# A two-layer block on one core: head unrolled, weight folding moved, lora products and first gather reordered, end halved, unread TensorE products in the head

### What does this kernel compute?

```python
x = L0_attn_x                                   # (4, 1024, 128) f32: 32 tiles of 128 tokens
xn = _layernorm(x)
s = _L0_attn_ref(xn, WQ, WK, WV)                # causal attention, a score of exactly 0 is masked too
g = _silu(_L0_ffn_ref(xn, router_w, expert_fc, expert_proj))   # top-1 of 8 experts, relu squared
x = x + s * g
xn = _layernorm(x)
s = _L1_attn_ref(xn, ...)                       # 16 heads x 4 points sampled from a row of 14 values, W_out, W_proj
g = _silu(_L1_ffn_ref(xn, wi, bi, wo, bo, lora_A, lora_B, gate_w, gate_b))
# shared FFN 128 -> 512 -> 128, for each of 2 chosen experts with its rank-16 lora, gated
x = x + s * g
```

### What does the change do?

SP now issues the layer-1 weights and the experts' second weights after all of x has landed; ScalarE's queue issued them at the start. The head is unrolled: VectorE has the moments of two groups under way ahead of the one it normalises, writes the normalised rows straight to `xn_tok`, and ScalarE's copies to `xn_tok` and `xnT_stage` are gone. The first queries and scores stand between the groups of the head. The folding of the layer-1 weights moves to attention of batch 3 (TensorE and ScalarE at p = 4, the bias rows of VectorE in `first_points`), and the routing is spread over batch 0's attention, with the ranks at p = 3. After the experts, the first two groups of rows are loaded one by one, and GpSimd's first steps are reordered. In each chunk VectorE makes the lora products before `outputs` of the chunk before. The last chunk's feed-forward output, sampled output, result and store are split into two halves. TensorE computes 23 products of a tile of ones that nobody reads, into a spare bank, before and after the first turn.

```diff
+            block1 = [(w_value_sb[:, :], w_value), (w_point_sb[:, :], w_point), (w_outT_sb[:, :], w_outT),
+                      (w_proj_sb[:, :], w_proj), (loraA_sb[:, :], loraA_T), (wiT_sb[:, :], wiT),
+                      (loraB_sb[:, :], loraB_T), (woT_sb[:, :, :], woT), (cols[:, :], col_w), (rows[:, :], row_w)]
+            assert len(block1) == N_BLOCK1
+            for dst, src in block1:
+                sp.dma_start(dst, src).then_inc(block1_w_loaded, 16)
+            sp.dma_start(projT_sb[:, :], projT).then_inc(moe_w_loaded, 16)
...
-            for c in range(GROUPS):
+            def load_g(c):
                 sp.dma_start(g_tok[:, GROUP * c:GROUP * c + GROUP, :],
                              g_dram[GROUP * c * P:GROUP * (c + 1) * P, :].rearrange("(i p) d -> p i d", p=P)).then_inc(g_gathered[c], 16)
-            for c in range(GROUPS):
+            def g_landed(c):
                 sp.wait_ge(g_gathered[c], 16)
                 sp.sem_inc(g_ready, 1)
-            with sp.Fori(0, BATCH) as b:
+            for c in range(2):
+                load_g(c)
+                g_landed(c)
...
+            for c in range(2, GROUPS):
+                load_g(c)
+            for c in range(2, GROUPS):
+                g_landed(c)
+            def store(b, k):
+                sp.wait_ge(out_ready, 2 * b + k + 1)
+                sp.dma_start(out_rows[bass.ds(2 * b + k, 1)].rearrange("c p i d -> p (c i) d"), result[k]).then_inc(out_stored[k], 16)
...
+            for half in range(2):
+                sp.wait_ge(out_ready, GROUPS + half)
+                sp.dma_start(out_rows[GROUPS - 1, :, 2 * half:2 * half + 2, :], result[1][:, 2 * half:2 * half + 2, :]).then_inc(out_stored[1], 16)
...
+            mixed(0)
+            gated(1)
+            deviation(GROUPS)
+            mix_x(1)
+            deviation(GROUPS + 1)
...
-            mixed(0)
-            deviation(GROUPS)
-            mixed(1)
-            deviation(GROUPS + 1)
...
-            def xnT_out(g, u):
-                act.wait_ge(xn_ready, g + 1)
-                act.activation(xn_tok[:, bass.ts(g, GROUP), 0:D], xn_stage[u][:, :, :], ACT.Copy).then_inc(xn_kept, 1)
-                act.wait_ge(xn_turned, 2 + g + 1)
-                act.activation(xnT_stage[u][:, :], bank[u], ACT.Copy).then_inc(xnT_staged, 1)
-                act.activation(xnT[:, bass.ts(g, GROUP * P)], bank[u], ACT.Copy).then_inc(xnT_ready, 1)
...
+            def xnT_out(g):
+                act.wait_ge(xn_turned, g + 1)
+                act.activation(xnT[:, bass.ts(g, GROUP * P)], bank[6 + g % 2], ACT.Copy).then_inc(xnT_ready, 1)
...
-            xnT_out(0, 0)
-            with act.Fori(0, GROUPS // 2 - 1) as i:
-                for u in range(2):
-                    xnT_out(2 * i + u + 1, 1 - u)
-                    values_out(2 * i + u, u)
-            xnT_out(GROUPS - 1, 1)
-            values_out(GROUPS - 2, 0)
-            q_out(0, 0)
-            values_out(GROUPS - 1, 1)
-
-            act.wait_ge(lmax_ready, 1)
-            act.activation(lg[:, :, :], lg[:, :, :], ACT.Exp).then_inc(lexp_ready, 1)
-
+            xnT_out(0)
+            for g in range(GROUPS):
+                if g + 1 < GROUPS:
+                    xnT_out(g + 1)
+                values_out(g)
+                if g == 2:
+                    q_out(0, 0)
+                if g == 4:
+                    score_out(0, 0)
+                    q_out(1, 1)
+                if g == 5:
+                    score_out(1, 1)
+                    q_out(2, 2)
...
-            folds_out()
...
-            attention(ATT1, False, {5: lambda: xT_out(0, 0)})
+            attention(ATT1, False, {4: folds_out, 5: lambda: xT_out(0, 0)})
...
+            def keep_running(turns):
+                for _ in range(turns):
+                    pe.matmul(bank[3], idle_rows[:, 0:P], idle_rows[:, :], start=True, stop=True)
+            pe.wait_ge(idle_rows_ready, 1)
+            keep_running(8)
...
+            def values(g):
+                pe.wait_ge(v_kept, 1 + g)
+                pe.wait_ge(xnT_ready, 2 + g + 1)
...
+                pe.wait_ge(qT_ready, TILES)
+                pe.wait_ge(score_kept, TILES - 1)
...
+            keep_running(10)
+            xn_block_turn(0)
+            keep_running(5)
+            for g in range(GROUPS):
+                if g + 1 < GROUPS:
+                    xn_block_turn(g + 1)
+                values(g)
+                if g == 2:
+                    queries(0, 0)
+                if g == 3:
+                    scores(0, 0)
+                    queries(0, 1)
+                if g == 5:
+                    scores(0, 1)
+                    queries(0, 2)
+                if g == 6:
+                    scores(0, 2)
+            def ranks():
+                flat = onehot[:, :, :].rearrange("p t e -> p (t e)")
+                pe.wait_ge(onehot_ready, 1)
+                pe.wait_ge(probT_ready, 1 + 4)
+                pe.matmul(bank[4][:, 0:TILES * E0], const("before"), flat, start=True, stop=True)
...
+            queries(0, 3)
+            pe.wait_ge(v_kept, 1 + GROUPS)
             pe.wait_ge(xnT_ready, 2 + GROUPS)
-            pe.wait_ge(v_kept, 2 + GROUPS - 1)
-            scores(0, 0)
-            queries(0, 1)
-            pe.wait_ge(v_kept, 2 + GROUPS)
-            folds()
-            scores(0, 1)
-
-            pe.wait_ge(onehot_ready, 1)
-            flat = onehot[:, :, :].rearrange("p t e -> p (t e)")
-            pe.matmul(bank[6][:, 0:TILES * E0], const("before"), flat, start=True, stop=True)
-            pe.matmul(bank[7][:, 0:TILES * E0], ones, flat, start=True, stop=True).then_inc(rank_done, 1)
-            queries(0, 2)
-            scores(0, 2)
-            queries(0, 3)
-            pe.wait_ge(counts_kept, 1)
-            pe.wait_ge(folds_kept, 1)
             prob_turn(0, 0)
-            with pe.Fori(0, ATT1) as b:
+            attention(0, True, {3: ranks})
...
-            attention(ATT1, False, {5: lambda: xn_turn(0), 6: lambda: project(0, 0)}, begun=True)
+            attention(ATT1, False, {4: folds, 5: lambda: xn_turn(0), 6: lambda: project(0, 0)}, begun=True)
...
-            def normalise_x(g, u, more=True):
-                if more:
-                    row_moments(x_tile(g + 1), 1 - u)
-                dve.wait_ge(xn_kept, g + 1)
-                dve.wait_ge(xn_turned, g + 1)
-                dve.wait_ge(rstd_ready, g + 1)
-                normalise(x_tile(g), xn_stage[u], 0, GROUP // 2, u)
-                if more:
-                    row_stats(1 - u)
-                normalise(x_tile(g), xn_stage[u], GROUP // 2, GROUP, u).then_inc(xn_ready, 1)
...
+            row_moments(x_tile(1), 1)
+            for g in range(GROUPS):
+                if g + 1 < GROUPS:
+                    row_stats((g + 1) % 4)
+                if g + 2 < GROUPS:
+                    if g % 2 == 0:
+                        dve.wait_ge(x_ready, g // 2 + 2)
+                    row_moments(x_tile(g + 2), g % 2)
+                dve.wait_ge(rstd_ready, g + 1)
+                normalise(x_tile(g), xn_tok[:, GROUP * g:GROUP * g + GROUP, 0:D], 0, GROUP, g % 4).then_inc(xn_ready, 1)
...
+            routing = {0: own_experts, 1: first_expert, 3: count_before, 4: expert_tiles, 5: tile_experts,
+                       6: in_turn(earlier_tiles, plus_rank, plus_first_row), 7: in_turn(own_expert, slots)}
...
+                    if p in sooner:
+                        sooner[p]()
...
-            dve.wait_ge(folds_kept, 1)
-            steps.link(dve.tensor_copy(cat_bias[:, :, :], over(row_bias[:, 0:3 * HP], BT)))
-            dve.tensor_tensor(cat_bias[:, :, HP:2 * HP], cat_bias[:, :, HP:2 * HP], each(const("ref"), HP), ALU.add).then_inc(cat_bias_ready, 1)
+            def point_biases():
+                dve.wait_ge(folds_kept, 1)
+                steps.link(dve.tensor_copy(cat_bias[:, :, :], over(row_bias[:, 0:3 * HP], BT)))
+                dve.tensor_tensor(cat_bias[:, :, HP:2 * HP], cat_bias[:, :, HP:2 * HP], each(const("ref"), HP), ALU.add).then_inc(cat_bias_ready, 1)
...
             def chunk(b, k, first=False, last=0):
                 c = 2 * b + k
+                lora_parts(c)
                 if not first:
                     outputs(c - 1)
-                lora_parts(c)
-                if not first:
                     sample_weights(c, k)
...
             def first_points():
 
+                point_biases()
                 mixed_stats(1)
...
+            gate_half(0)
+            product_half(0)
+            gate_half(1)
             dve.wait_ge(out_stored[1], 16 * BATCH)
-            dve.wait_ge(num_ready, GROUPS)
-            dve.tensor_tensor(result[1], num, x_tok[:, bass.ts(GROUPS - 1, GROUP), :], ALU.add).then_inc(out_ready, 1)
+            result_half(0)
+            product_half(1)
+            result_half(1)
```

(67 more changed lines are left out.)

172 lines of the change are left out of this document (89 added, 83 removed).

### What does the profiler show before the change?

How to read it: one execution, slowest core, us unless ns; L and a number is a source line. 1 busy time by engine, 2 the same in 40 slices (tenths; PEclk the granted TensorE clock), 3 DMA queues, 4 the chain that set the end, 5 groups by cost and what they waited for, 6 DMA issues and landing times.

```text
span 421.9 us, 8679 instructions
## 1 busy us (share of the span) xinstructions
PE 370.3 (88%) x2209; PEld 277.9 (66%) x2210; DVE 299.7 (71%) x906; ACT 256.7 (61%) x570; POOL 234.3 (56%) x233
## 2 busy tenths in 40 slices
PE   0568989999979999999878895999989998999994
PEld 0457667677769999999657554575656655575744
DVE  2776788877755555555686999696969696977671
ACT  1586656666644434343453995495959778686942
POOL 1451400777725666665552246848686786858370
PEclk9999999999999999999996999899999999999999
DMA  8893020111125655664260000000100000000001
GB/s 254 318 198 48 2 90 12 45 46 49 50 74 165 196 188 181 200 189 148 65 168 0 2 0 1 2 25 0 29 0 26 1 25 0 19 6 0 26 0 50
DMA packets 33160, 30.54 MB, mean 72 GB/s; under 512 B 3073, under 2 KB 26370, under 8 KB 33010
## 3 DMA queue, kind: packets, MB, share of 16 engines
q1 hardware_dynamic: 28992, 22.15, 19.2%
q0 software_dynamic: 2272, 4.67, 3.2%
q10 hardware_dynamic: 1874, 3.45, 2.2%
HBM read 20.93 MB, written 9.34 MB: 72 GB/s over the span
## 4 chain that ended last, share of the span: by engine, by line
PE 36%; DVE 15%; issue 12%; ACT 12%; POOL 11%; DMA 10%; SPq 2%; DVEq 0%; POOLq 0%; ACTq 0%
POOL xs_sorted L487 8%; PE psum L989 6%; PE psum L997 6%; PE psum L1116 5%; DMA g_rows<-ys,row_token 5%; DMA x_tok<-in_x 4%; PE psum L1111 4%; ACT v_tok L740 3%; PE psum L1059 2%; ACT xn_tok L740 2%; PE psum L1140 2%; DVE xn_stage L1219 2%; PE psum L1122 2%; PE psum L930 1%; PE psum L906 1%
## 5 line engine op out<-in xcount | busy, mean ns | idle before, releaser
L504 POOL DMA_INDIRECT g_rows<-ys,row_token x39 | 41.4, 1061 | 24.5 <-issue 8.3
L487 POOL DMA_INDIRECT xs_sorted<-xn_tok,slot x32 | 35.4, 1107 | 34.5 <-DVE slot L1295 25.0
L669 ACT ACTIVATE score<-score,nmax 128x1024 f32<-128x1024 f32 (+7 forms) x32 | 24.8, 775 | 35.1 <-DVE nmax L1309 35.0
L997 PE MATMUL psum<-projT_sb,hT 128*128 x312 | 42.9, 281 | 0.0
L989 PE MATMUL psum<-xsT,g_all 128*128 128x128 f32 x312 | 42.4, 279 | 0.2
L930 PE MATMUL psum<-v_tok,probT 128*128 (+1 forms) x288 | 39.2, 282 | 1.2 <-DVE s_tok L1321 0.8
L712 ACT ACTIVATE xnT_stage<-psum 128x128 f32<-128x128 f32 x39 | 10.8, 278 | 46.6 <-PE psum L997 45.4
L989 PEld LDWEIGHTS psum<-xsT,g_all 128*128 128x128 f32 x312 | 37.8, 191 | 2.0 <-issue 1.3
L997 PEld LDWEIGHTS psum<-projT_sb,hT 128*128 128x128 f32 x312 | 37.8, 191 | 0.8 <-issue 0.2
L930 PEld LDWEIGHTS psum<-v_tok,probT 128*128 128x128 f32 x288 | 35.3, 194 | 3.9 <-DVE s_tok L1321 1.8
L789 ACT ACTIVATE projT_sb<-psum,cols 128x512 f32<-128x512 f32 x32 | 22.0, 687 | 24.8 <-PE psum L1116 24.7
(11 more groups left out here) (202 smaller groups left out, 920.1 us busy)
## 6 DMA issues: line engine op xcount, KB each, us to landing
g_all<-in_fc SPq DMA_DIRECT2D x39, 256.0 KB, 2.8
xs_sorted<-zeros SPq DMA_DIRECT2D x1, 2515.5 KB, 16.1
xs<-xs_sorted SPq DMA_DIRECT2D x39, 64.5 KB, 2.3
x_tok<-in_x SPq DMA_DIRECT2D x4, 512.0 KB, 11.7
projT_sb<-in_projT ACTq DMA_DIRECT2D x1, 2048.0 KB, 11.0
g_all<-g_rows SPq DMA_DIRECT2D x8, 256.0 KB, 5.7
out<-probT SPq DMA_DIRECT2D x4, 256.0 KB, 2.3
out<-score SPq DMA_DIRECT2D x4, 256.0 KB, 2.3
```

What stands on the lines that cost most here:

```text
L487: pool.indirect_dma_start(out=xs_dram, out_offset=bass.IndirectOffsetOnAxis(ap=slot[:, i:i + 1], axis=0), in_=xn_tok[:, i, :], in_offset=N ...
L504: pool.indirect_dma_start(out=g_dram, out_offset=bass.IndirectOffsetOnAxis(ap=row_token[u][:, :], axis=0), in_=ys[u][:, :], in_offset=None ...
L997: ins = pe.matmul(tile_of(bank[6 + u % 2], 0), tile_of(hT[u % 2], k), projT_sb[:, bass.ds(at + k * D, D)], start=(k == 0), stop=(k == HB - 1))
```

### What were the times without the change?

| what | before |
|---|---|
| time, median of 3 runs (lowest to highest) | 426.67 us (425.85 to 427.89) |
| the profiled execution's own time / its span | 423.78 us / 421.9 us |
| busy: PE, DVE, ACT, POOL | 88%, 71%, 61%, 56% of the span |
| granted TensorE clock, mean of the span | 0.986 |
| in the chain: the first expert slot's transpose starts | 121.83 us |
| in the chain: GpSimd begins mixing layer 0 into x | 214.06 us |
| in the chain, one chunk: ACT gates the feed-forward output (L798) / DVE makes its first lora product (L1486) | 329.92 us / 332.28 us |
| in the chain: last product of TensorE / last addition on VectorE starts | 411.00 us (3.78 us long) / 418.29 us |

### Did it help?

Faster: a run takes 1.6% less time than it did.

The changed kernel takes 419.77 us (median of 4 runs, 418.12 to 421.48) against 426.26 us (425.23 to 427.89) before: a ratio of 0.9844 with a 95% interval of 0.9815 to 0.9874, so 5.4 to 7.9 us less. The forecast was 407.4 us, in a range of 400 to 415. The profiled execution took 420.87 us by its own clock, with a span of 419.0 us and a mean granted clock of 0.979 (0.986 before). The two profiled executions differ by 2.9 us and the medians by 6.5, so one profile places a stage to some 2 us and not better. The ratios are of fast executions (one slow one of the kernel before, at 486.77 us with a granted clock of 0.755, is left out), and they can differ by some tenths of a per cent from the quotient of the medians.

A forecast was written before the change was run, and what follows sets the result against it. The prediction took the head to bound everything up to the experts. Its terms, 13 (head) + 2.5 (fetch) - 2 (folding) + 4 (lora products) + 1.8 (end) = 19.3 us off 426.7, gave 407.4 us, 400 to 415 in 8 of 10 cases.

The forecast's parts named there:

- The head: Everything up to the experts: slots known, and experts started, 13 us sooner.
- GpSimd's power: Head, VectorE normalising x: without the wait for it a group takes about 2.0 us for 2.8.
- The next step: Head, from the last normalised group to the first mix: 6 to 8 us left of 14.1, by early scores and folding gone.
- the added routing: Batch 0's attention: VectorE gets 2 to 3 us more routing there.
- The experts: Experts' start: set by the scatters and the attention of batches 1 and 2, moving with the head, 13 us sooner.
- The sooner fetch: After the experts: a 256 KB load takes 2.8 us by itself, 5.7 among eight; 2.5 us less before mixing.
- The late folding: Stage after the experts: folding and bias rows stand in its busy path, 2 us more.
- The rival that I had named: Routing holds VectorE, slots no sooner; late folding costs 5 us, end and chunks give 3: 429 us; slower 0.02.
- The lora products: Chunks: no wait for ScalarE's gate and tanh, over 1 us in each of 7; 4 us counted for all.
- The end: Last 7 us of the kernel: halving it gives 1.8 us.
- The unread products: Head: clock already granted at 1.00, so they bring nothing and cost nothing that is waited for.

### Why was the prediction wrong?

The forecast was faster, and it is; but 19.3 us less were predicted and 6.5 measured (426.26 to 419.77 us). The main cause of the gain is that the head ends 8 us sooner; the main cause of the miss is that the forecast gave the head 13, and took the later stages to keep their lengths or shrink, where three of them grew. Term by term:

**The head: 13 us forecast, 8 measured.** The forecast had the last group of x normalised 8 us sooner, at 25 us, with x alone on the queues and GpSimd's power hidden. It was at 26.1 us (32.6 before), nearly held: that group still waited 0.69 us for the power. The next step was mis-sized. From there to the first mix (TensorE's product of probabilities and values) 6 to 8 us were forecast, and 9.3 passed (14.0 before). VectorE had the maximum of the first block at 29.3 us, but ScalarE's stream had the copies of the last values ahead of its exponential, and TensorE computed these values only behind the scores of another block: the exponential started at 32.2 us. (That is read from the timeline; no run moved these copies.) In attention of batch 0 the added routing took 3.1 us (29.4 us from first mix to slots, 26.3 before), where 2 to 3 were forecast. So 6.5 + 4.7 - 3.1 = 8.1 us reached the slots, and 8.0 the experts. That this is the main cause of the gain is shown by the two halves: the changed kernel with the fetch of the expert rows and the end as before takes 418.29 us, a ratio of 0.9864, while fetch and end alone on the kernel before take 422.23 (0.993); and neither the new order of the lora products nor the unread products, taken out one at a time, makes the kernel slower. Much of it hangs on the folding of the layer-1 weights having left the head: put back there, it delays the slots from 64.8 to 70.3 us, in part because TensorE then runs a stretch at a lowered clock (0.90 from 36 to 66 us), and the kernel takes 421.17 us.

**The experts: taken to last as before, 4.1 us longer measured.** The forecast let the experts "move with the head". The 39 slots took 81.9 us before and 86.0 after. Of the eight profiled kernels the four whose granted clock fell below 1.00 as the experts started took 84.1 to 86.0 us, the four at 1.00 took 81.9 to 83.4. In the changed kernel the first 16 products, at the lowered clock, took 3.06 us in place of 1.98, and TensorE waited 1.5 us once for a load of expert rows. What decides where the clock falls there is open: TensorE had been idle for 1.7 to 1.9 us just before the first transpose in all eight. It did not fall there in the two profiled kernels with the old head, nor in two of the six with the new one.

**The sooner fetch: 2.5 us forecast, 2.2 measured by itself, a loss beside the late folding.** The rows did come sooner: GpSimd began 4.2 us after its last scatter in place of 7.0. On the kernel before, with the fetch sooner and the end halved and nothing else, the stretch from the last expert product to the last mix fell from 29.7 to 27.5 us. In the changed kernel GpSimd multiplied and added while VectorE masked one score block, whose three operations took 0.72, 1.38 and 1.48 us for 0.28, 0.36 and 0.56. ScalarE waited for them, TensorE for ScalarE (1.87 us), the granted clock fell to 0.60 (213 to 218 us), and the folding that stands just there took 5.1 us for 3.1. With the fetch alone put back that stretch takes 29.1 us for 31.4, and the kernel 416.98 us, 1.8 to 2.8 less than the whole change at the edge of the noise. In three profiled kernels with both the sooner fetch and the late folding the stretch took 30.2 to 31.5 us, in two with the late folding alone 28.0 and 29.1. The failed step is to price the transfer alone and not what it sets going. The Trainium skill, page "SBUF — State Buffer", section "Who interferes with whom", says that a VectorE operation with two SBUF inputs, beside a GpSimd operation that reads SBUF, or one in a two-port mode, needs the port pair that GpSimd uses, and that the one that comes second is blocked for the whole of the other. The trace agrees: each of the three ends 0.2 to 0.4 us after the GpSimd operation that was running when it started.

**The late folding: 2 us forecast, 2.8 measured beside the sooner fetch.** With only the folding moved back into the head, the stretch from the last expert product to the last mix fell from 31.4 to 28.6 us; in the changed kernel VectorE waited 5.0 us there for the mix behind the folding. What it costs at full clock is not shown cleanly: with the fetch and the end as before the stretch took 28.0 us with the folding in it and 29.7 in the kernel before without, but the kernel before ran a part of it at the lower clock (0.50 from 223 to 228 us) and the other none. The rival that I had named, 5 us for the late folding, named the right place; its other half, a head that gains nothing, was wrong.

**The lora products: 4 us forecast, none.** VectorE no longer waited for the gate and tanh, as forecast (7.8 us in five chunks with the old order, of which the profile puts 5.6 down to the tanh). But its weighting of the samples moved forward into a running GpSimd operation and took 3.10 us for 1.98, and TensorE's wait for the lora products came back as one for the hidden sums (on its matrix products 5.1 us, against 4.7 + 0.6 with the old order). With the old order back the kernel takes 418.04 us, not more than with the new. I had seen that TensorE's 113.9 busy us of 120 left little, and still booked most of what they left; a busy TensorE was no proof of a gain in either direction.

**The end: 1.8 us forecast, 2.1 measured** (from the last 32 products' start to the end of the span, 11.0 to 8.9 us), in every kernel that has it.

**The unread products: nothing forecast, nothing shown at the end.** My reason was wrong. The clock that I read as 1.00 in the head of the kernel before came from windows in which TensorE did little (0.80 us of work in the first 12) or had its first products behind it (20 to 32 us). In that kernel the first turns (transposes on TensorE) took 1.1 us and the first values 2.0, later ones 0.7 and 1.1, and the changed kernel without the unread products does the same. The granted clock in the profile reads 1.00 there as well (from 12 to 18 us, with TensorE busy throughout the last 2), so here the lengths of the products show the lower speed and the clock does not; why is not shown. The products save 0.9 us of the slots, and the kernel without them takes 418.33 us with an interval that holds the changed kernel's ratio. The Trainium skill, page "TensorE: Matmul & The Clock Gate", section "🔬 Part 1: The HAM clock gate (the "warmup" mystery)", has a TensorE that comes out of idleness run at half its clock first; the lengths agree in these rows, by a factor of 1.6 to 1.9.

My range was too narrow above all because the terms were added as if stages kept their lengths. In profiled spans the forecast's 13, 0, + 0.5 (fetch less folding), + 4 and + 1.8 us became 8.0 (start of the experts) - 4.1 (experts) - 1.7 (from the last expert product to the last mix) - 1.3 (the chunks) + 2.1 (the end) = 3.0 us, the 2.9 us of the two spans but for rounding; the medians' 6.5 us say that these two executions were a good one of the kernel before and a poor one of the changed.

### What carries over to other kernels?

A transfer or an engine made earlier is worth its own microseconds only if what it then runs beside is not on the path: before moving it, look in the timeline for the VectorE operations with SBUF inputs that GpSimd will now overlap, and for what TensorE does behind them. An optional block of products is best placed where TensorE has not just been waiting: behind a wait of 1.87 us the folding took 5.1 us, and 3.1 where TensorE had not waited. And when a wait is taken away between two busy engines, ask for the next wait of the same pair before booking it.

### What did the runs show that I had not expected?

The parts may not add up: the half with the head brings 5.8 us (4.0 to 7.6) and the half with fetch and end 3.0 (2.3 to 3.7), the whole 6.6 (5.4 to 7.9), and the whole less one of its parts (the fetch) 8.5 by its ratio of 0.9801. The end times alone hardly tell this from noise; that the fetch gains in one kernel and loses in the other is seen in the timelines.

Most kernels with the new head scatter more from run to run than those with the old. The six with the new head lie 2.2, 3.3, 3.4, 4.8, 5.2 and 6.0 us apart from lowest to highest in 4 to 9 runs; the kernel before 2.6 us in 18 (424.25 to 426.87), and with fetch and end alone 3.2 in 10.

In the last full chunk of the changed kernel the 32 feed-forward products took 5.46 us, behind a wait of 1.74 us; with the lora products as before the same products took 3.84 behind 0.65. TensorE in the changed kernel, then with the old order:

```profile
389.58 0.38 PE L1178 MATMUL psum<-bo_parts,ones_bf 3*128 3x512 bf16 x1 [1.74 <-DVE projT_sb L1561]
390.23 5.46 PE L1183 MATMUL psum<-woT_sb,projT_sb 128*128 128x128 f32 x32 [0.27 <-DVE projT_sb L1561]
```
```profile
389.43 0.39 PE L1178 MATMUL psum<-bo_parts,ones_bf 3*128 3x512 bf16 x1 [0.65 <-DVE projT_sb L1561]
390.08 3.84 PE L1183 MATMUL psum<-woT_sb,projT_sb 128*128 128x128 f32 x32 [0.27 <-DVE projT_sb L1561]
```

A wait of one more microsecond on the same engine thus came with 1.6 us more in the products behind it. It is not the wait alone: of the five kernels with the new order four took 5.46 or 5.47 us behind 1.73 or 1.74, but the one with the folding back in the head took 3.84 behind 1.72. In that kernel the chunks took 177.6 us, against 179.2 to 179.4 in the four and 178.1 to 178.7 in the three with the old order; so the new order may be worth half a microsecond to one in the chunks where this block stays at full speed, which single profiles do not show.
